# Cross-attention: the last output product in two column halves, and Q of unit 1 in pieces of nine, three and three

**Trace summary.** One profiled execution on the slowest core, in us unless ns is written; L12 is line 12 of the kernel. 1 busy time (PEld: TensorE's weight loads), 2 busy tenths in 40 slices (PEclk: granted clock), 3 DMA queues, 4 the chain that ended last, 5 costly groups with the idle time before them and its releaser, 6 DMA issues.

```text
span 396.2 us, 10790 instructions
## 1 busy us (share of the span) xinstructions
PE 391.4 (99%) x4452; PEld 291.4 (74%) x4452; DVE 338.4 (85%) x459; ACT 129.5 (33%) x196; POOL 154.0 (39%) x127
## 2 busy tenths in 40 slices
PE   8999999999999999999999999999999999999996
PEld 7788787777777677777777677777777677776775
DVE  5589788989998999999999999999999998999523
ACT  6245343544324322333223322333223322232100
POOL 0143643595425722562226532462226532222200
PEclk9999999999999999999999999999999999999999
DMA  8999964675548644764467454664467544444565
GB/s 292 409 325 311 268 183 117 203 206 169 179 140 240 173 138 129 216 191 133 132 190 218 130 140 134 225 177 125 124 214 201 133 134 127 138 148 121 147 170 216
DMA packets 42993, 72.96 MB, mean 184 GB/s; under 512 B 10560, under 2 KB 10688, under 8 KB 42944
## 3 DMA queue, kind: packets, MB, share of 16 engines
q1 hardware_dynamic: 37824, 67.02, 55.1%
q10 hardware_dynamic: 5120, 5.25, 5.3%
HBM read 35.53 MB, written 10.49 MB: 116 GB/s over the span
## 4 chain that ended last, share of the span: by engine, by line
PE 93%; DMA 2%; SPq 2%; DVE 2%; issue 0%
PE ps L658 67%; PE ps L709 10%; PE ps L695 9%; PE ps L748 5%; DMA wki_raw<-in_w_k_ip 2%; PE ps L754 1%; SPq L265 1%; SPq L285 1%; DMA prob_k<-prob_t 1%; DVE prob_t L554 0%; DVE text_max L518 0%; PE ps L777 0%; DVE prob L524 0%; PE ps L797 0%; SPq L247 0%
## 5 line engine op out<-in xcount | busy, mean ns | idle before, releaser
L364 POOL TENSOR_TENSOR prob<-prob,rden 128x1104 f32<-128x1104 f32 x40 | 82.2, 2055 | 197.5 <-DVE rden L547 197.5
L554 DVE STREAM_TRANSPOSE prob_t<-prob 128x1536 f32<-128x1536 f32 x40 | 70.7, 1766 | 0.4 <-POOL prob L366 0.4
L405 ACT ACTIVATE prob<-prob 128x1232 f32<-128x1232 f32 x40 | 50.0, 1249 | 59.4 <-DVE prob L535 59.4
L518 DVE TENSOR_REDUCE text_max<-ps 128x16 f32<-128x1104 f32 x40 | 52.1, 1302 | 15.6 <-PE ps L695 15.1
L658 PEld LDWEIGHTS ps<-x_hi,wq_hi 128*128 128x128 f32 x200 | 34.6, 188 | 32.8 <-issue 27.8
L658 PE MATMUL ps<-x_hi,wq_hi 128*128 128x512 f32 x200 | 58.7, 416 | 0.0
L448 ACT ACTIVATE o_hi<-ps 128x512 fp32r<-128x512 f32 x40 | 23.6, 591 | 100.1 <-PE ps L709 96.5
L658 PE MATMUL ps<-o_hi,wo_hi 128*128 128x512 f32 x200 | 55.8, 392 | 0.0
L658 PE MATMUL ps<-o_hi,wo_lo 128*128 128x512 f32 x200 | 55.1, 389 | 0.0
L658 PE MATMUL ps<-o_lo,wo_hi 128*128 128x512 f32 x200 | 55.1, 389 | 0.0
L658 PE MATMUL ps<-x_hi,wq_lo 128*128 128x512 f32 x200 | 54.1, 393 | 0.0
(11 more groups left out here) (58 smaller groups left out, 341.3 us busy)
## 6 DMA issues: line engine op xcount, KB each, us to landing
prob_k<-prob_t SPq DMA_DIRECT2D x320, 64.0 KB
stage<-in_x SPq DMA_DIRECT2D x40, 256.0 KB, 3.7
res<-in_x SPq DMA_DIRECT2D x35, 256.0 KB
out_tiles<-res SPq DMA_DIRECT2D x35, 256.0 KB, 2.3
prob_k<-prob_t ACTq DMA_DIRECT2D x160, 32.0 KB
wki_raw<-in_w_k_ip SPq DMA_DIRECT2D x5, 512.0 KB, 6.6
wv_raw<-in_w_v SPq DMA_DIRECT2D x5, 512.0 KB, 5.6
wvi_raw<-in_w_v_ip SPq DMA_DIRECT2D x5, 512.0 KB, 7.5
```

What stands on the lines that cost most here:

```text
L364: nc.gpsimd.tensor_tensor(e[:, :, 0:TEXT], e[:, :, 0:TEXT], rden[:, par, 0, :].unsqueeze(2).to_broadcast([P, QT * HG, TEXT]), ALU.mult)
L405: nc.scalar.activation(prob[:, c % 2, :, 0:TOKENS], prob[:, c % 2, :, 0:TOKENS], ACT.Exp).then_inc(exp_done, 1)
L518: nc.vector.tensor_reduce(text_max[:, par, :, :], s[:, :, :, 0:TEXT], AX_X, ALU.max).then_inc(text_max_done, 1)
L554: nc.vector.transpose(prob_t[:, c % 2, :, :, :].rearrange("p k n r -> p n k r"), prob[:, c % 2, :, :].rearrange("p n (k r) -> p n k r", r= ...
```

**Starting point.**

| what | value |
|---|---|
| time, median of 3 runs | 398.84 us (398.68 to 399.76) |
| the profiled execution's own time | 397.95 us |
| its span | 396.2 us |
| TensorE (PE) matmul busy | 391.4 us, 99% |
| VectorE (DVE) busy | 338.4 us, 85% |
| ScalarE (ACT) / GpSimd (POOL) busy | 129.5 us / 154.0 us |
| granted TensorE clock | 9 or more tenths in every slice |

**Computes.**

```python
B, S, D, HEADS = 2, 2048, 640, 20          # 32 channels per head
text, ip_h = ctx[:, :69], ctx[:, 69:]      # 77 tokens of 1024 channels: 69 text, 4 dummy, 4 image
q = split_heads(x @ w_q)
out_text = sdpa(q, split_heads(text @ w_k), split_heads(text @ w_v))
out_ip = sdpa(q, split_heads(ip_h @ w_k_ip), split_heads(ip_h @ w_v_ip), mask=ip_mask(bbox))
out = merge_heads(out_text) + merge_heads(out_ip)
return out @ w_out + b_out + x             # all float32
```

**Change tried.** The last output product (unit 39) is made as 15 matmuls of columns 0 to 255 in bank 3, then 15 of columns 256 to 511 in bank 4. VectorE finishes each half by itself, and SyncE stores each by itself. In the prologue, the pieces of Q of unit 1 (15 matmuls) are nine, three and three instead of seven, four and four. Nothing else is changed.

```diff
--- before.py
+++ after.py
@@ -119,6 +119,7 @@
         ps = es.enter_context(nc.psum_tensor("ps", [P, 8, 512], F32))
         Q_BANK, OUT_BANK, O_BANK = 4, 5, 7
         LAST_BANKS = [6, 0, 1, 2, 3]
+        FINAL_BANKS = [3, 4]
 
 
         WARM_BANK, WARM = 3, 11
@@ -279,6 +280,11 @@
                 sp.wait_ge(finished, c + 1)
                 sp.dma_start(out[c], out_tile(c)[0]).then_inc(stored[c % 2], 16)
 
+            def store_half(half):
+                cols = slice(W // 2 * half, W // 2 * half + W // 2)
+                sp.wait_ge(finished, UNITS + half)
+                sp.dma_start(out[UNITS - 1][:, cols], stage[:, LATE - 1, cols]).then_inc(stored[1], 16)
+
             def prologue():
                 load(("w_q", 0))
                 for kt in range(KD):
@@ -328,12 +334,14 @@
             def epilogue():
                 for c in range(UNITS - LATE, UNITS):
                     residual(c)
-                for c in range(UNITS - BEHIND_OUT - 1, UNITS):
+                for c in range(UNITS - BEHIND_OUT - 1, UNITS - 1):
                     store(c)
                     if c + 2 < UNITS - LATE:
                         residual(c + 2)
-                for k in range(2):
-                    sp.wait_ge(stored[k], 16 * (UNITS // 2))
+                for half in range(2):
+                    store_half(half)
+                sp.wait_ge(stored[0], 16 * (UNITS // 2))
+                sp.wait_ge(stored[1], 16 * (UNITS // 2 + 1))
 
             turns(prologue, step, epilogue)
 
@@ -573,6 +581,18 @@
                                                scalar=bias[:, c % KD:c % KD + 1], in1=tile,
                                                op0=ALU.add, op1=ALU.add).then_inc(finished, 1)
 
+            def finish_half(half):
+
+                c = UNITS - 1
+                cols = slice(W // 2 * half, W // 2 * half + W // 2)
+                dve.wait_ge(out_made, UNITS + half)
+                if half == 0:
+                    dve.wait_ge(late_loaded[LATE - 1], 16)
+                tile = stage[:, LATE - 1, cols]
+                nc.vector.scalar_tensor_tensor(out=tile, in0=ps[:, FINAL_BANKS[half], cols],
+                                               scalar=bias[:, c % KD:c % KD + 1], in1=tile,
+                                               op0=ALU.add, op1=ALU.add).then_inc(finished, 1)
+
             def masks():
 
                 steps = [0]
@@ -642,8 +662,10 @@
                 finish(UNITS - BEHIND_OUT)
                 for c in range(UNITS - 2, UNITS):
                     o_low(c)
-                for c in range(UNITS - KD, UNITS):
+                for c in range(UNITS - KD, UNITS - 1):
                     finish(c, LAST_BANKS[c % KD])
+                for half in range(2):
+                    finish_half(half)
 
             turns(prologue, step, epilogue)
 
@@ -742,6 +764,17 @@
                 if kts[-1] == KD - 1:
                     last.then_inc(out_made, 1)
 
+            def make_final(half):
+
+                cols = slice(W // 2 * half, W // 2 * half + W // 2)
+                g = KD - 1
+                for n in whole:
+                    kind, kt = n % 3, n // 3
+                    w, o = ((wo_hi, o_hi), (wo_lo, o_hi), (wo_hi, o_lo))[kind]
+                    last = nc.tensor.matmul(ps[:, FINAL_BANKS[half], cols], w[:, g, P * kt:P * kt + P], o[:, BATCH - 1, kt, cols],
+                                            start=(n == 0), stop=(n == 3 * KD - 1))
+                last.then_inc(out_made, 1)
+
             def text_part(dst, raw, kts=range(KC)):
                 for kt in kts:
                     text = ctx_sb[:, kt, 0:BATCH * TEXT].rearrange("p (b n) -> p b n", b=BATCH)
@@ -802,15 +835,15 @@
                 for n in range(WARM):
                     nc.tensor.matmul(ps[:, WARM_BANK, 0:P], q[:, 0, 0:P], q[:, 0, 0:P], start=True, stop=True)
                 make_q(0, whole)
-                make_q(1, whole[0:7])
+                make_q(1, whole[0:9])
                 pe.wait_ge(ctx_loaded, 16)
                 k_image(0)
                 for half in range(2):
                     k_text(0, range(KC // 2 * half, KC // 2 * half + KC // 2))
                 k_fold(0)
-                make_q(1, whole[7:11])
+                make_q(1, whole[9:12])
                 make_scores(0)
-                make_q(1, whole[11:15])
+                make_q(1, whole[12:15])
                 k_text(1)
                 k_image(1)
                 k_text(2)
@@ -878,7 +911,10 @@
                     make_last(g, range(KD - 2, KD - 1))
                 for g in range(KD - 1):
                     make_last(g, range(KD - 1, KD))
-                make_last(KD - 1, range(0, KD))
+                pe.wait_ge(o_lo_done, UNITS)
+                pe.wait_ge(finished, UNITS - BEHIND_OUT)
+                for half in range(2):
+                    make_final(half)
 
             turns(prologue, step, epilogue)
```

**Outcome.** The kernel needs nearly the same time, 0.23% less.

The changed kernel took 398.42 us (median of 22 runs, 396.79 to 399.87), the kernel before 399.16 us (22 runs, 398.18 to 400.6). The ratio on record is 0.9977, 95% interval 0.9967 to 0.9988: about 0.9 us less, by the interval 0.5 to 1.3. The profiled execution has a span of 396.0 us (its own time 397.80), against 396.2. A pair of single executions can't show the gain, since they differ in more than the change touches; stretch by stretch it can be read.

The account below looks back on a forecast made before the run. TensorE, busy for 99% of the span, was taken to bound the kernel. Start -0.4, finish -0.3, packets -0.35 and half-width matmuls +0.2 sum to -0.85 us: 398.84 to 398.0 us, 8 in 10 between 397.3 and 398.9.

Parts of the forecast that it names:

- The finish of half a tile: At the end, on DVE: only the second half's finish follows the last matmul, 0.45 us, 0.3 saved.
- The packets of half a store: At the end: the last store's packets move for 0.35 us with halves, 0.35 saved.
- the rest of the store: At the end: the store's fixed time beside its moving packets, claimed to stay as it was.
- Thirty half-width matmuls in place of fifteen: Last product on TensorE: 30 x 0.12 against 15 x 0.225 us costs 0.2 us.
- the strongest way to the other side: Last product: half-width matmuls cost as much as full ones, 3.4 us more, 401.2 us; chance of slower 0.06.
- The prologue: At the start: two Q matmuls fill empty slots before the first keys and delay nothing; 0.45 us, counted as 0.4.
- The step that failed: After the start: no later wait takes the gain back, since TensorE's own earlier work releases the waits between; no size.
- a small risk: At the start: key weights of units 1 and 2 may land too late, losing some of 0.45 us; 0.4 counted.

Follow-up runs that it names:

- Each part alone: Only the last product in halves, or only Q of unit 1 in nine, three and three, against the kernel before; each averaged 398.78 us over 24 runs.

**Why the prediction was right, and where a step of it missed.**

The kernel got faster by about 0.9 us by the ratio of the first comparison (0.9977, interval 0.9967 to 0.9988; medians 399.16 and 398.42 us); over all comparisons, with 34 runs of the changed kernel against 80 of the one before, by 0.66 us (0.33 to 0.98). The forecast was 0.85 us less, 398.0 us, with a range that holds the 398.42. That 0.85 lies so near the first 0.9 is in part luck: the traces give 0.42 at the end and 0.3 at the start, about 0.7. The main cause is the tail: behind the last matmul only half a tile is finished and stored, which takes 0.42 us net out of the last stretch, from the first matmul of the last product to the end of the span (6.90 to 6.48 us). The rest, by the traces 0.3 us when the key weights needed later come in time, is the prologue, where two Q matmuls run while TensorE would wait for the first image-key weights.

- The finish of half a tile was put at 0.45 us, 0.3 less than the whole. It took 0.48, 0.27 less. The Trainium skill's page "VectorE: DVE Perf Modes", section "The TRN2 errata — SBUF-src ops pay a fixed extra latency per instruction", gives 120 cycles plus one per element at 0.96 GHz for an operation from PSUM to SBUF. The difference estimated by it, 256 cycles or 0.267 us, is just the measured 0.27, while the whole finish is 0.66 us by it and 0.75 in the trace, which decides.
- The packets of half a store were put at 0.35 us, 0.35 less than the whole, and the rest of the store was to stay. What lies behind the finish went from 2.56 to 2.21 us, just that, but the split was not: the packets moved for 0.48 us in place of 0.72, 0.24 less, and most of the rest, about 0.09, came from the stretch between the last packet and the end of the span (0.97 to 0.88), which was to stay. So the size of this term came right by two errors that cancel, which is luck. From issue to landing it is 2.0 to 1.7 us. The Trainium skill's page "DMA: Bandwidth & Descriptors", section "Anatomy of one DMA — SWDGE (gpsimd) path", has a fixed part of about 2.0 us and bytes over 436e9 per second, for transfers that GpSimd issues. By its second part 128 KB fewer are an estimated 0.30 us, near the 0.3 between 2.0 and 1.7; its fixed part is not that of this store, which SyncE issues and which landed after 2.0 us in all with 256 KB.
- Thirty half-width matmuls in place of fifteen were to cost 0.2 us at a pitch of 0.12. They cost 0.20, at 0.12. That the weight loads allow such a pitch was read from the 138-column key matmuls, whose 16 rows in the trace, each with a full weight load, stand 0.13 us apart, and it held. An estimate from the two pitches: 256 columns more cost 0.106 us (0.226 against 0.12), so about 0.014 us of a matmul doesn't shrink with its width, and fifteen matmuls more are the 0.20. So the strongest way to the other side, a half matmul as costly as a full one (3.4 us more), didn't come.
- The prologue was priced at 0.4 us, with the claim that the two matmuls fit their slots and delay nothing. The idle time was there: in the three traces with seven matmuls ahead 0.36 to 0.45 us stood open between the slot of the last one and the first key matmul, and with only one matmul ahead, six moved the other way, the key matmul still started 0.13 us after the landing of its weights, with 1.75 us of idle time before it, and the kernel took 399.99 us against 398.68. But two slots of 0.225 us don't quite fit. The first key matmul needs 0.10 us more behind the slot of the last Q matmul, in all four traces with nine ahead, and the forecast filled the gap to its very end: its second slot runs from 11.28 to 11.51, where the key matmul starts. In the two traces with nine ahead whose landing can be read the key matmul came about 0.17 and 0.18 us later than its weights allowed; 0.47 us saved behind it makes 0.3 net. This term, put at 0.4, was sized too large.
- The step that failed is that no later wait takes the gain back, because the waits between are released by TensorE's own earlier work. A transfer releases one of them, that of the key weights of unit 2, which the forecast had named and taken for a small risk. In two of the four traces of the pieces nine, three and three TensorE waited 0.64 and 1.04 us for them, in none of the three of seven, four and four. They are requested when the keys of unit 0 are folded, so the path from the landing of the image-key weights over the first keys to that request isn't shortened by moving Q, and is even lengthened by the 0.17 us. Where they land 4.2 to 4.4 us after issue, TensorE comes after them and the 0.3 us stay; where they land 5.6 or 6.0 us after it, they set the time, and by the estimate that follows nothing is left of the gain at the start. For the execution with 5.6 us, from the same durations and with the 0.17 us of another trace: with seven ahead the request would have been 0.17 us earlier and so the text keys too, so that the moved matmuls cost 0.17 there.

What stays open: whether the pieces make that landing later or it was chance that both late ones fell to them; and the share of each part in the measured time. Each part alone averaged 0.29 us less than before, with intervals that reach zero (-0.66 to 0.08 for the start, -0.63 to 0.04 for the end). Taken with and without the other part each is worth 0.33 us, 0.06 to 0.61 for the end and 0.06 to 0.60 for the start, if the parts add. How often the late landing comes in executions without a trace isn't known.

**What to carry to other kernels.**

At the end of a kernel, the piece behind the last matmul can be halved with profit when a half-width matmul costs close to half: here 0.20 us of TensorE bought 0.27 of finish and 0.35 of what follows it. At the start, a gap ahead of a transfer can be filled with ready work, but the gap is as wide as that execution's transfers make it, less the 0.10 us that the waiting matmul needs behind the last one put in, and a later transfer that is requested along the same path keeps its own time: read the slack to every landing behind the place (here the text keys of unit 2 at 20.18 us against the landing of their weights at 15.26 + 4.4 = 19.66) before the gain is counted. Effects of a few tenths in a time whose runs have a standard deviation of 0.8 us are read in stretches with fixed ends.

**What the runs showed of the hardware.**

- After 1.75 us without a matmul the granted clock of TensorE fell from 1.00 to 0.50 (2.4 to 1.2 GHz) about 1 us after work had begun again, and stayed there to about 16 us, which cost 1.5 us over 16 matmuls. That was in the profiled execution with only one Q matmul ahead of the first keys; nine of that kernel's twelve runs have a mean granted clock of 1.000. A wait of 1.04 us, for the key weights of unit 2 in a trace with nine ahead, had no such fall behind it:

```profile
19.00:22.00 3.00, 1.96 (x28) 1.56 (x28) 2.07 (x3) 1.41 (x3) 1.54 (x1) 1.00 1.01 380
22.00:25.00 3.00, 3.00 (x94) 2.77 (x95) 1.85 (x3) 1.27 (x4) 0.59 (x1) 1.00 0.62 189
```

- The same load of 512 KB landed between 3.5 and 6.0 us after its issue in the traces, and one of image-key weights, asked for at the same 4.48 us, between 6.9 and 8.0 in the six in which it can be read. The first image-key matmul started between 11.51 and 12.63 us, with the same loads requested up to there.
- The long middle, from the text keys of unit 2 to the last product, took between 369.1 and 370.7 us in the eight traces, and no order by variant is seen in them. Those 1.6 us are twice the effect studied.
